# Down product of a feed-forward chunk placed behind gate/up of the second next chunk instead of the next one

## The diff under test

Only the two lists change. `("N", ic - 2)` now follows `("F", ic)`, where `("N", ic - 1)` did; the pieces of the next batch keep their places among the gate/up products. Slots, banks and waits stay as they are.

```diff
-FFN_LAST = [("F", 0)] + [u for ic in range(1, IC) for u in (("F", ic), ("N", ic - 1))] + [("N", IC - 1)]
-FFN_NEXT = [("F", 0), ("F", 1), ("N", 0), ("F", 2), ("T", 0), ("N", 1), ("F", 3), ("X", 0), ("N", 2), ("Y", 0),
-            ("F", 4), ("N", 3), ("F", 5), ("N", 4), ("D", 0), ("F", 6), ("N", 5), ("D", 1), ("F", 7), ("N", 6),
-            ("D", 2), ("X", 1), ("F", 8), ("N", 7), ("D", 3), ("F", 9), ("N", 8), ("Y", 1), ("D", 4), ("F", 10),
-            ("M", 0), ("N", 9), ("N", 10)]
+FFN_LAST = [("F", 0), ("F", 1)] + [u for ic in range(2, IC) for u in (("F", ic), ("N", ic - 2))] + [
+    ("N", IC - 2), ("N", IC - 1)]
+FFN_NEXT = [("F", 0), ("F", 1), ("F", 2), ("N", 0), ("T", 0), ("F", 3), ("X", 0), ("N", 1), ("Y", 0), ("F", 4), ("N", 2),
+            ("F", 5), ("N", 3), ("D", 0), ("F", 6), ("N", 4), ("D", 1), ("F", 7), ("N", 5), ("D", 2), ("X", 1), ("F", 8),
+            ("N", 6), ("D", 3), ("F", 9), ("N", 7), ("Y", 1), ("D", 4), ("F", 10), ("N", 8), ("M", 0), ("N", 9), ("N", 10)]
```

## The computation

```python
h = _layernorm(x) * (1 + ca) + sa
x = x + ga * _L0_attn_ref(h, ...)
h = _layernorm(x) * (1 + cb) + sb
gate = _bitlinear(h, w_gate)      # 1376 columns
up = _bitlinear(h, w_up)
inter = gate * up
x = x + gb * _bitlinear(inter, w_down)
```

## Where the time went without the edit

| | |
|---|---|
| median of three runs | 1146.9 us (1145.01 to 1147.61) |
| profiled execution, its own time | 1146.9 us |
| its span in the profile | 1145.2 us |
| TensorE busy | 1041.5 us, 91% |
| VectorE busy | 647.0 us, 56% |
| ScalarE busy | 456.9 us, 40% |
| GpSimd busy | 388.7 us, 34% |

### One profiled run, no edit

One profiled execution on the slowest core, in us unless ns is written; L12 is line 12 of the kernel. 1 busy time (PEld: TensorE's weight loads), 2 busy tenths in 40 slices (PEclk: granted clock), 3 DMA queues, 4 the chain that ended last, 5 costly groups with the idle time before them and its releaser, 6 DMA issues.

```text
span 1145.2 us, 18635 instructions
## 1 busy us (share of the span) xinstructions
PE 1041.5 (91%) x5894; PEld 695.7 (61%) x5894; DVE 647.0 (56%) x1921; ACT 456.9 (40%) x847; POOL 388.7 (34%) x436
## 2 busy tenths in 40 slices
PE   6737899999999999999999899999999999999897
PEld 1624556554777665665777565665777665664685
DVE  3734666773745566664736466664735566662522
ACT  0532545452331454552331455553322454551321
POOL 2002645530221555540211546451212555540101
PEclk9757999989999999999999999999999999999999
DMA  9942424330020422221020322221020422211000
GB/s 354 307 94 46 117 69 124 78 113 1 10 29 10 93 46 41 45 50 38 10 29 17 88 38 48 38 57 38 10 29 10 93 47 39 46 13 37 10 1 37
DMA packets 33018, 68.61 MB, mean 60 GB/s; under 512 B 4532, under 2 KB 7604, under 8 KB 31828
## 3 DMA queue, kind: packets, MB, share of 16 engines
q1 hardware_dynamic: 30616, 58.48, 22.0%
q10 hardware_dynamic: 2304, 8.91, 2.2%
HBM read 37.71 MB, written 4.24 MB: 37 GB/s over the span
## 4 chain that ended last, share of the span: by engine, by line
PE 48%; issue 12%; POOL 3%; ACT 2%; DMA 2%; DVE 2%; SPq 0%; POOLq 0%; ACTq 0%; DVEq 0%
PE ps L1196 7%; PE ps L1011 5%; PE ps L1035 5%; PE ps L1002 5%; PE ps L1043 5%; PE ps L1036 5%; PE ps L1037 5%; PE ps L1050 4%; PE ps L1220 4%; PE ps L1098 2%; DMA raw<-st 1%; POOL h_lo L708 1%; ACT pts L913 1%; POOL pts L837 1%; DMA qh<-mrow_sb 1%
## 5 line engine op out<-in xcount | busy, mean ns | idle before, releaser
L1273 DVE CUSTOM_DVE_ANT_0 ps<-ps,mask 128x512 f32<-128x512 f32 (+3 forms) x512 | 237.1, 522 | 144.1 <-PE ps L1011 138.0
L913 ACT ACTIVATE pts<-ps 128x512 f32<-128x512 f32 (+2 forms) x384 | 196.9, 524 | 120.3 <-PE ps L1037 112.7
L837 POOL TENSOR_SCALAR_AFFINE_SELECT pts<-pts 128x256 f32<-128x256 f32 x256 | 107.0, 434 | 273.9 <-ACT pts L913 273.5
L1035 PE MATMUL ps<-qh,k_hi 128*128 128x512 f32 (+2 forms) x384 | 175.4, 457 | 6.2 <-DMA qh<-mrow_sb 5.1
L828 POOL TENSOR_TENSOR ql<-raw,qh 96x1024 fp32r<-96x1024 f32 x64 | 152.6, 2387 | 36.0 <-ACT qh L900 36.0
L1036 PE MATMUL ps<-qh,k_lo 96*128 96x512 f32 (+2 forms) x384 | 139.4, 363 | 0.0
L1037 PE MATMUL ps<-ql,k_hi 96*128 96x512 f32 (+2 forms) x384 | 138.3, 360 | 0.0
L1011 PE MATMUL ps<-k_hi,qh 96*128 96x512 f32 (+3 forms) x512 | 119.1, 336 | 13.4 <-ACT qh L900 11.1
L1098 PE MATMUL ps<-g_sb,ut_sb 128*128 128x512 f32 x256 | 112.8, 594 | 2.6 <-DVE ut_sb L1291 2.6
L1011 PEld LDWEIGHTS ps<-k_hi,qh 96*128 96x128 f32 x512 | 86.9, 191 | 42.9 <-issue 25.3
L1002 PE MATMUL ps<-qnT,wq_sb 128*128 128x512 f32 x192 | 104.5, 634 | 8.8 <-PEq L456 5.5
(11 more groups left out here) (153 smaller groups left out, 1562.3 us busy)
## 6 DMA issues: line engine op xcount, KB each, us to landing
raw<-st SPq DMA_DIRECT2D x96, 256.0 KB, 4.2
wo_g<-wo ACTq DMA_DIRECT2D x8, 1024.0 KB, 4.7
x_sb<-x SPq DMA_DIRECT2D x4, 1024.0 KB, 5.4
x_res<-x SPq DMA_DIRECT2D x4, 1024.0 KB, 5.2
out<-ut_sb SPq DMA_DIRECT2D x16, 256.0 KB, 2.0
gate_raw<-wg SPq DMA_DIRECT2D x1, 2752.0 KB, 23.7
up_raw<-wu SPq DMA_DIRECT2D x1, 2752.0 KB, 13.6
down_raw<-wd SPq DMA_DIRECT2D x1, 2560.0 KB, 17.3
```

Of the source, the lines that this page charges most:

```text
L913: act.activation(p_of(kc, h0, nh), ps_of(kc, nh, i % 3), ACT.Exp, scale=SCALE).then_inc(e_done, 1)
L1035: pe.matmul(o, k_hi[:, k], qh[:, h0:h0 + nh, kc * P:], start=True, stop=False)
L1273: dve.tensor_tensor_reduce(ps[:, bank, off:off + n], ps[:, bank, off:off + n], mask[:, S - n:S], 1.0, NEG, ALU.add, ALU.max, mt[:, h * TC ...
```

## Measured

Slower: a run takes 1.0% more time than it did.

| | before | after |
|---|---|---|
| median of five runs | 1146.9 us (1145.01 to 1147.73) | 1160.19 us (1154.8 to 1161.44) |
| span of the profiled execution | 1145.2 us | 1157.0 us |
| TensorE busy | 1041.5 us | 1045.6 us |
| feed-forward start to next feed-forward start, first batch | 259.6 us | 269.4 us |
| second batch | 259.3 us | 260.8 us |

The change made the kernel slower: the ratio of the two groups of runs is 1.0105, 95% interval 1.0078 to 1.0133 (that of the two medians is 1.0116). The four stretches (between the starts of the first gate/up matmul of each batch, from the timeline) differ by +9.8, +1.5, +2.5 and -1.6 us. So the first batch carries most of the loss, and the last one, whose list has no pieces of a next batch, gains.

What follows compares the result with a forecast made beforehand. The prediction took TensorE to work nearly without a gap in the feed-forward. Its terms, 6.7 + 2.4 + 0.5 - 6.0 = 3.6 us slower, gave 1150.5 us, range 1146.0 to 1154.5.

Steps and rivals of the forecast that it cites:

- the direction: Whole kernel: 3.6 us, 0.3% slower; chances 0.61 slower, 0.29 within 0.2%, 0.10 faster.
- the place where it costs most: Gate/up of chunk 4, released by the rotations of the next batch's queries: 2.2 us later, 6.7 us over three batches.
- the gain: First and last down product of each batch: TensorE's eight waits for `i_lo`, 6.0 us, all counted as removed.
- the wait ahead of F4: Gate/up of chunk 4 starts 7.1 to 7.2 us after the query matmuls begin, not 4.95: 2.2 us later per batch.
- the next batch's score maxima ahead of gate/up of chunk 8 (F8): `i_lo` ends 3.3 instead of 2.5 us after its gate/up, delaying VectorE's maxima: 0.8 us per batch, 2.4 in all.
- F3: Gate/up of chunk 3 may wait 0.2 us for chunk 2's product; 0.5 us in the sum.
- the forecast's own terms: Down product 1.8 us, pipeline about 0.2, then 0.65 + 0.05 + 0.7 for `i_hi` and `i_lo`; rotations 2.4 us later.
- the first batch was counted as one of three equal ones: Delay of gate/up of chunk 4 taken as the same 2.2 us in three batches, 6.7 us; the last batch only gains.
- The forecast's price: Cost of the two slots for `i_hi` and `i_lo`: 6.7 + 2.4 + 0.5 us, before 6.0 us of removed waits.
- The way in which it could have ended on the other side: Rotations end about a microsecond earlier, so the queries' transfer and maxima start earlier and hide the 2.2 us: 1143 us.
- the 6.7 us: Gate/up of chunk 4 starting 2.2 us later behind the rotations, summed over three batches.

## Afterwards

### Why the prediction was too small by a factor of over three

**The main cause.** The kernel became 1.05% slower by the ratio of its runs (medians 1160.19 against 1146.9 us) because `i_hi` and `i_lo`, the high and low part of a chunk's product, have only two slots. Rounding chunk ic must wait for the down product of chunk ic - 2, and the new order puts that product behind gate/up of ic. ScalarE and VectorE work in order, so the pieces of the next batch behind the subtract wait too, and TensorE then waits for them. With a third slot and the same order the kernel took 1138.43 us where the kernel before took 1144.99 us, 0.62% faster; the rounding then waited 0 us for the down product, against 102.7 us with two slots.

**Right: the direction, and the place where it costs most.** The forecast was 1150.5 us, slower, from a wait of gate/up of chunk 4 (F4) for the rotations of the next batch's queries. That wait rose from 0.37 to 3.07 us in the second and third batch and from 1.39 to 4.23 us in the first.

**Right: the gain.** The 6.0 us that the down product waited for `i_lo` are gone. In the last batch, which has no pieces of a next one, the new order gained 1.6 us.

**Mis-sized: the wait ahead of F4.** The forecast had F4 start 7.1 to 7.2 us after the queries began, 2.2 us later than before; it was 7.64 us, 2.7 later. The term was short by about 0.5 us, and 0.44 of it is the down product: it was taken at 1.8 us, as it runs behind a gate/up product, but behind the query matmuls its first matmul took 0.80 us and the whole product 2.25 us. The trace of before had the same 2.25 us at that place, from its first matmul at 584.46 us to what followed it:

```profile
586.71 1.02 PE L1002 MATMUL ps<-qnT,wq_sb 128*128 128x512 f32 x2
```

**Mis-sized a little: the next batch's score maxima ahead of gate/up of chunk 8 (F8), and F3.** Forecast for F8 were 0.8 us in each of three batches, 2.4 in all; the forecast's own terms (1.8 + 0.2 + 0.65 + 0.05 + 0.7 = 3.4, not 3.3, against 2.5) give 0.9 and 2.7. The wait rose from 1.92 to 3.04 us in the first and appeared with 0.78 us in the other two: 2.7 us. F3 was put at 0.5 us in all; it waited 0.90 us in the first batch and not at all in the others.

**The step that failed: the first batch was counted as one of three equal ones, and what a longer wait sets off was put at nothing.** The forecast's price is 3.2 us for each of the three batches, less the waits for `i_lo` that go away there: 1.75 us net in the first, 1.4 in the second and third. By the traces, from the start of its feed-forward to that of the next, the first batch lost 9.8 us, the second 1.5 and the third 2.5. (The second batch agrees better than the stretch repeats: in four traces with the new order there it took 260.2 to 261.6 us.) So the forecast missed 8.0 us in the first batch, and 6.2 of these are TensorE's clock (2.78 and 1.07) and a collision (2.39). With the old order in the first batch alone, the kernel took 1148.7 us, a ratio of 1.0036 to the kernel before instead of 1.0105. These two consequences of the wait were not in the sum:

- TensorE's clock. In the first batch F4 took 6.62 us at a granted clock of 0.53, in the third 5.38 us at 0.68, instead of 3.84 us at full clock: 2.8 and 1.5 us. Not all of it stays: in the second and third batch F8 began only 0.7 to 1.0 us later where F4 was 1.3 to 1.5 us longer, in part because F6 then no longer waited 0.4 to 0.5 us for `inter`. Over all traces F4 was slow in 6 of 8 cases behind a wait of 3.06 to 4.23 us, and in none of 10 behind up to 1.5 us. With 12 spare matmuls in the wait, F4 took its normal time in all three batches, and the kernel took 1151.36 us, a ratio of 1.0052, though it did more work. The Trainium skill, page "TensorE: Matmul & The Clock Gate", section "HAM oscillation — how this bites in real kernels", says that a wait between bursts of matmuls can send the clock back to its lower level, so that the next burst starts slow; these traces agree in 6 of the 8 cases, in the changed kernel with granted clocks of 0.53 and 0.68 right behind the waits.
- A collision with work that only the first batch has: there VectorE also makes the ternary `up_w`. F4 late and slow pushed that work into GpSimd's two subtracts for `ql`, the low part of the next batch's queries (340.35 to 345.53 us); two operations took 2.82 and 2.48 instead of 0.75 and 0.48 us, the product `inter` of chunk 5 stood behind them, and F6 waited for it 2.67 instead of 0.28 us. With the clock kept up by spare matmuls F4 was as late but not slow, the ternary work was done ahead of the subtracts, and F6 waited 0.28 us; so it was the slow F4 that set the collision off. With the ternary work moved ahead, F6 waited 0.29 us, and the kernel took 1150.9 us, but F4 of the first batch was not slow in that execution either, so it does not part the two. In the feed-forward of the other batches and kernels these subtracts stretched only `i_lo` of chunk 5 (1.77 to 2.53 instead of 0.69 us), for which TensorE did not wait. The Trainium skill, page "SBUF — State Buffer", section "SBUF: two separate sides", says that GpSimd and VectorE, the latter in certain modes or with two inputs in SBUF, share a pair of ports, held by one operation to its end while the other blocks; the trace agrees in that the two stretched operations grew by about 2.0 us each, while each subtract of GpSimd is some 2.4 us long, and in that `i_lo`, with two inputs in SBUF, is stretched beside a subtract and `inter`, with one, is not.

For the first batch the pieces add up: wait ahead of F4 2.84, F4's clock 2.78, F6 2.39, wait ahead of F8 1.12, F8's clock 1.07 (6.45 against 5.38 us), F3 0.90, less 1.19 for the first and 0.26 for the last down product: 9.65 of 9.8 us.

**The way in which it could have ended on the other side did not come.** The forecast named an earlier start of the queries' transfer, by about a microsecond, that would hide the wait, and 1143 us for it. (Without the 6.7 us the forecast's own terms give 1143.8 us; the removed waits alone would give 1140.9.) Counted from the start of the feed-forward, the release of F4 by the rotations came 0.4 us earlier in the second and third batch (26.3 against 26.7 us), with one down product less done by then, and 1.0 us later in the first (28.5 against 27.5 us). Nothing was hidden: TensorE itself stood idle for the wait ahead of F4, and the wait for the maxima ahead of F8 grew too.

**What stays open.** Whether the clock falls behind a wait of 3 to 4 us differs between executions and batches (2 of 8 did not). That this makes the spread of the changed kernel's runs (6.6 us against 2.7) is likely, but only argued: one execution of each kernel was traced. F8 of the first batch shows that shorter waits are not safe: behind 1.9 us it was slow in two of three traces (5.38 against 3.83 us). The old order with a third slot was not run.

### What to carry to other kernels

To let a consumer lag one more step, count the slots of every buffer between: with two slots, a lag of two puts the producer's wait behind the very product that was moved away, and here one more slot of 4 KB per partition turned 1.05% slower into 0.62% faster. Follow the late instruction down its in-order engine to what stands behind it, above all pieces of another stage that the bottleneck engine needs. Cost each instance of a repeated stage by its own rows: here the first one had extra work, and there a wait of a few microseconds grew into nearly ten through the clock and a collision.

### What the runs showed of the hardware

- Behind a wait of 3.06 to 4.23 us TensorE ran part of the next product at half clock in 6 of 8 cases, which made that product 1.3 to 2.8 us longer; 12 matmuls that nobody reads, put into the wait, kept it at full clock in all three batches.
- GpSimd's subtracts stretched VectorE's operations on SBUF from 0.48, 0.69 and 0.75 to 2.48, 2.53 and 2.82 us, but not its product out of PSUM: with the spare matmuls, `inter` of chunk 5 ran at 341.41 us beside the two subtracts (340.03 to 344.78 us), and took 0.69 us as always.
- A down product right behind the query matmuls took 2.25 us, 0.44 more than behind gate/up (1.81).
